# Layer 1's grouped expert results scattered to their tokens' own places, and small POOL adds between scatters

## The chip, the cores and the metric

The kernel runs on one core of a Trainium2 chip, as one program with one launch. The metric is the device time of that program in microseconds, as the median of several runs. The engines are named as in the profile: PE is TensorE, DVE is VectorE, ACT is ScalarE, POOL is GpSimd, SP is SyncE. PEld are TensorE's weight loads, and PEq, POOLq, SPq the queues that hold register, branch, semaphore and DMA-issuing instructions.

## The reference

The input is x with 16 sequences of 256 tokens of 128 numbers (4096 tokens). Four layers follow one another. Each normalises x and adds two branches, a sequence mixer and an expert layer, to it:

```
x = x + L0_attn(xn) + L0_ffn(xn)   # selective scan (mamba); top-2 of 16 experts, capacity 512
x = x + L1_attn(xn) + L1_ffn(xn)   # causal attention, 16 heads; top-2 of 9 gated experts
x = x + L2_attn(xn) + L2_ffn(xn)   # attention with low-rank terms; dense experts
x = x + L3_attn(xn) + L3_ffn(xn)   # gated attention unit; top-1 of 8 experts, capacity
```

In layer 0's experts one is zero, one copies, two give a constant vector, and twelve are two-layer networks:

```
combined = (gathered * w[:, None]).reshape(N, TOP_K, Hd).sum(axis=1)
out = combined / jnp.where(gate_sums > 0, gate_sums, 1.0)
```

Layer 0's mixer ends in `y @ W_out + b_out`, and layer 1's in `out @ Wo.T + bo`; these are the two biases that are spoken of below. In layer 1's experts every token's two results are weighted and summed:

```
for e in range(e_tot):
    h = jax.nn.silu(x_flat @ ew1[e].T) * (x_flat @ ew3[e].T)
    out = out + cw[:, e:e + 1] * (h @ ew2[e].T)
```

## The kernel before

Tokens lie in 32 tiles of 128 (partitions are tokens); `g.x` is the running sum, `g.xn` the normalised rows and `g.xn_t` their transpose. `g.xn_row` is the buffer of `g.xn` with two more columns in each row of 130, ID and WEIGHT. The program is a chain of sections; each ends with a barrier of all engines and the clearing of its semaphores (`section`, L67). Inside one, every engine runs a list of instructions written out by hand, in order, and waits on semaphores. An instruction that waits holds all that stand behind it on its engine.

**Layer 0, front** (`mamba_front`, L361). TensorE projects and convolves batch by batch (L489, L493); among them stand `chunk(ch)` (L461, L462) and `steps(ch)` (L472). DVE's `take(ch)` (L561, L562) copies a chunk's result for `steps`, and `give(ch)` (L567) takes the result of `steps`; `finish(ch)` (L574) closes a chunk with ACT's exponent and logarithm. Ahead of `take(0)` DVE adds `b_out` to all of `g.x` (L585); between the chunks it adds the two constant experts' vectors, weighted by `const_w`, tile by tile (`add_consts`, L579, 64 instructions). POOL scatters the rows to their experts' places in `disp`, one tile and choice at a time (`scatter_choice`, L1039): 56 of 64 in the front, 8 in the scan, with a new iota of the places (`mark_choice`, L1031) between the first choice and the second, after all 32 scatters of the first have landed.

**Layer 0, scan** (`mamba_scan`, L612). Per unit (256 of them) DVE runs a scan step (L974) and a product (L981). POOL makes the scan's inputs, `bu` (the view calls it xn_t, L782), up to six ahead, from B rows that SP loads. The twelve experts run beside it, one per 6 steps (12 units): tokens are loaded to `exin`, TensorE computes, DVE's `take_result(e)` (L995) writes `eyo`, and POOL scatters it back with four indirect stores (`give_back`, L768). `take_result(e)` waits until the four stores of expert e - 1 have landed, as there is one `eyo`.

**Layer 1** (`layer1` L1428, `attention` L2061, `grouped` L1269). After routing, POOL scatters 64 times (32 tiles, two choices, L1020) into `disp1`, each pair gated by steps of the projections or the attention, with 16 bias adds of 256 columns in one block after the 17th tile (L2240). TensorE runs attention steps up to MID (6 of 16 sequences). SP then loads the first tokens (`first_tokens`, L1286), and the grouped stage runs 72 tiles of 128 rows: transpose (L1309), up (L1319), transposes (L1329), down (L1340), DVE's copy to `yo` (L1403), and POOL's plain store to `ybuf1` (L1418), in the grouped order. Two token buffers are used. After it the attention goes on; POOL gathers each token's two results (64 gathers, L2261) and DVE adds them with their weights to `g.x` (`sum_rows`, 64 instructions, L2504), spread over the remaining steps. DVE's add of an attention block's output is L2536.

## Time and profile before

| | before |
|---|---|
| runs, median (lowest to highest) | 1788.49 us (1786.56 to 1794.72) |
| the profiled execution, its span | 1789.07 us, 1787.3 us |
| mean granted TensorE clock | 0.928 |
| PE, PEld busy | 1489.1 us (83%), 917.6 us (51%) |
| DVE, ACT, POOL busy | 1286.8 us (72%), 942.6 us (53%), 806.4 us (45%) |

The stages, in us from the span's start: loads, norm and routing to 66; layer 0's front to 161 (its routing runs beside it at first); its scan to 692; layer 1's norm and routing to 736, projections and six sequences of attention to 868, grouped experts 877 to 1047, the rest of the attention to 1182; layer 2 to 1544, layer 3 to 1787. A busy share is over the whole span; what a change is worth in a stage is read from that stage's own rows. In the timelines a row begins with its start and its duration, `x16` stands for so many instructions in a row, and the bracket gives the engine's idle time ahead of it and what ended it.

### The profile page before, as it was taken

The page shows a single profiled execution, that of the slowest core. Times are in us where ns is not written, and L with a number is a line of the kernel's source. Part 1 is how long each engine was busy: PE and PEld are TensorE (multiplying, and loading weights), DVE is VectorE, ACT ScalarE, POOL GpSimd, SP SyncE. Part 2 cuts the span into 40 slices and gives each one's busy share as a digit, 9 for nine tenths or more (in the row PEclk, how much of TensorE's full clock was granted, in tenths as well). Part 3 has the DMA queues.
Part 4 walks back from the last instruction along what each step waited for, and adds up shares of the span by engine and source line. Part 5 has one row for each costly group of instructions (what it writes and reads, how often), then busy time and mean ns, then how long its engine had stood idle before and what let it go on. Part 6 is the DMA issues. An engine that isn't in the chain of part 4 may idle for free. (4 is left out here: it accounts for less than half of the span.)

```text
span 1787.3 us, 32127 instructions
## 1 busy us (share of the span) xinstructions
PE 1489.1 (83%) x11190; PEld 917.6 (51%) x11190; DVE 1286.8 (72%) x2331; ACT 942.6 (53%) x1777; POOL 806.4 (45%) x814
## 2 busy tenths in 40 slices
PE   5994688888977877569799999955889999877997
PEld 5771244444432325346577776632345444556886
DVE  7735999899999997876444469868743899565335
ACT  1235577777756742535444456635654677533442
POOL 1477888788886761575122245522400000047341
PEclk9996999999999997869899999976899999779999
DMA  4523977776767753565312136306431242221223
GB/s 144 158 72 68 196 173 174 175 191 174 172 152 203 178 150 113 220 180 115 62 57 60 57 63 104 64 13 189 83 67 48 38 73 39 81 85 53 78 81 100
DMA packets 194334, 201.26 MB, mean 113 GB/s; under 512 B 23127, under 2 KB 143218, under 8 KB 193920
## 3 DMA queue, kind: packets, MB, share of 16 engines
q1 hardware_dynamic: 181816, 177.19, 41.6%
q0 software_dynamic: 12288, 21.98, 4.5%
q8 instruction: 93, 1.52, 0.4%
q14 instruction: 65, 0.53, 0.1%
q10 hardware_dynamic: 72, 0.03, 0.0%
HBM read 144.37 MB, written 57.34 MB: 113 GB/s over the span
## 5 line engine op out<-in xcount | busy, mean ns | idle before, releaser
L782 POOL TENSOR_TENSOR xn_t<-scan_b_rows,scan_du 128x512 f32<-128x512 f32 x256 | 326.2, 1291 | 96.2 <-DMA scan_b_rows<-states 60.5
L806 PE MATMUL banks<-scan_hc,ident 128*128 128x512 f32 x512 | 284.8, 645 | 81.7 <-DVE scan_hc L981 80.9
L974 DVE TENSOR_TENSOR_SCAN banks<-banks,xn_t 128x512 f32<-128x512 f32 x256 | 312.7, 1222 | 21.6 <-POOL xn_t L782 18.9
L2426 ACT ACTIVATE att_pr<-banks 128x768 f32<-128x768 f32 (+1 forms) x256 | 234.2, 916 | 122.0 <-PE banks L2318 70.4
L806 PEld LDWEIGHTS banks<-scan_hc,ident 128*128 128x128 f32 x512 | 84.4, 196 | 227.7 <-DVE scan_hc L981 205.9
L908 ACT ACTIVATE banks<-delta,scan_exp_centre,a_neg 128x510 f32<-128x510 f32 x256 | 198.6, 776 | 0.3
L981 DVE TENSOR_TENSOR scan_hc<-banks,scan_c_rows 128x512 f32<-128x512 f32 x256 | 176.9, 691 | 8.8
L2471 DVE TENSOR_REDUCE att_mb<-banks 128x4 f32<-128x1024 f32 x128 | 153.8, 1221 | 17.8 <-PE banks L2285 12.5
L2334 PE MATMUL banks<-att_pr,att_vx 128*32 128x256 f32 (+1 forms) x2048 | 153.0, 372 | 5.0 <-ACT att_ot L2431 3.5
L2467 DVE TENSOR_REDUCE att_mb<-banks 128x6 f32<-128x768 f32 x128 | 121.6, 956 | 33.0 <-PE banks L2292 30.4
L2285 PE MATMUL banks<-att_ks,att_qs 48*128 48x256 bf16 (+1 forms) x1024 | 110.4, 273 | 41.6 <-DMA att_ks<-k_parts 36.3
L1600 POOL IOTA xn_tok<- 128x32 int32 x1 | 0.2, 193 | 302.2 <-POOLq L77 302.2
L907 ACT COPY banks<-zeros 128x2 f32<-128x2 f32 x256 | 40.7, 159 | 158.5 <-DVE scan_hc L981 147.9
L2310 PE MATMUL banks<-att_qs,att_ks 50*128 50x256 bf16 (+1 forms) x1024 | 107.9, 267 | 12.2 <-DMA att_qs<-att_mt 10.6
L1418 POOL DMA_DIRECT2D ybuf<-att_yo x72 | 38.8, 539 | 153.8 <-DVE att_yo L1403 150.3
L1039 POOL DMA_INDIRECT disp<-xn_tok,places x64 | 84.3, 1317 | 44.4 <-DVEq L1207 25.3
L1319 PE MATMUL banks<-grouped_w,att_xt 128*128 x288 | 99.5, 469 | 0.5 <-DVE att_xt L1385 0.3
L1368 ACT ACTIVATE att_a<-banks 128x352 f32<-128x352 f32 x72 | 33.4, 464 | 106.1 <-PE banks L1319 106.1
L1020 POOL DMA_INDIRECT disp<-xn_tok,places x64 | 64.9, 1015 | 52.4 <-ACT att_pr L2426 16.0
L1385 DVE COPY att_xt<-banks 128x128 f32<-128x128 f32 x72 | 20.9, 291 | 80.1 <-PE banks L1309 80.1
L2285 PEld LDWEIGHTS banks<-att_ks,att_qs 48*128 48x128 bf16 x1024 | 48.1, 98 | 59.3 <-issue 25.8
L2310 PEld LDWEIGHTS banks<-att_qs,att_ks 50*128 50x128 bf16 x1024 | 39.8, 95 | 66.6 <-issue 38.2
(385 smaller groups left out, 3202.3 us busy)
## 6 DMA issues: line engine op xcount, KB each, us to landing
scan_b_rows<-states SPq DMA_DIRECT2D x128, 256.0 KB, 5.4
scan_c_rows<-states SPq DMA_DIRECT2D x128, 256.0 KB, 4.5
scan_ew<-f_packed SPq DMA_DIRECT2D x12, 578.0 KB, 5.4
q_parts<-att_p_parts SPq DMA_DIRECT2D x16, 384.0 KB, 3.8
k_parts<-att_p_parts SPq DMA_DIRECT2D x16, 384.0 KB, 5.5
att_qs<-q_parts SPq DMA_DIRECT2D x64, 96.0 KB
att_ks<-k_parts SPq DMA_DIRECT2D x64, 96.0 KB
gau_ew<-f_packed SPq DMA_DIRECT2D x8, 578.0 KB
```

The source lines that it names most:

```text
L782: nc.gpsimd.tensor_tensor(bu[:, i % AHEAD], b_rows[:, q % HELD], du[:, b % 2, c], ALU.mult).then_inc(s.bu_made, 1)
L806: nc.tensor.matmul(g.ps[:, Y_BANK[c], :], g.ident[:], hc[:, i % RING], start=False, stop=(q % DS == DS - 1)).then_inc(s.sum_done, 1)
L908: nc.scalar.activation(inner(g.ps[:, DA + i % RING, :]), inner(delta[:, c, span(b)]), ACT.Exp, scale=a_neg[:, c, n:n + 1], bias=exp_centre ...
L974: v.tensor_tensor_scan(states, states, bu[:, i % AHEAD], 0.0, ALU.mult, ALU.add).then_inc(s.scan_done, 1)
L981: v.tensor_tensor(hc[:, i % RING], states, c_rows[:, q % HELD], ALU.mult).then_inc(s.hc_ready, 1)
L1319: ins = nc.tensor.matmul(g.ps[:, 4 * p + 1 + m, 0:H1], xt[:, p, :], rows(w13[:, bass.ds(expert[j], 1), m * H1:(m + 1) * H1]), start=True, ...
L2285: ins = nc.tensor.matmul(g.ps[:, 2 * m_slot(i) + half, lo:hi], qs[rows_of, p, j, q * P:(q + 1) * P], ks[rows_of, p, j, 0:hi - lo], start=T ...
L2310: ins = nc.tensor.matmul(g.ps[:, 2 * s_slot(i) + half, k * T:k * T + T - q0], ks[rows_of, p, j, k * P:(k + 1) * P], qs[rows_of, p, j, q0:T ...
L2334: ins = nc.tensor.matmul(g.ps[r * 32:(r + 1) * 32, O_BANK, q0:T], vx[:, b % 2, k, 4 * jg + r, :], pr[:, i % RING, half, k * T:k * T + T - q0],
L2426: nc.scalar.activation(pr[:, i % RING], g.ps[:, at:at + 2, 0:W], ACT.Exp, scale=scale).then_inc(s.p_ready, 1)
L2467: v.tensor_reduce(mb[:, b % 2, j, :].rearrange("p (g n) -> p g n", g=2), g.ps[:, at:at + 2, 0:W].rearrange("p g (n k) -> p g n k", k=P), A ...
L2471: v.tensor_reduce(mb[:, b % 2, j, :], g.ps[:, at:at + 2, :].rearrange("p g (n k) -> p (g n) k", k=T), AX_X, ALU.max).then_inc(s.m_taken, 1)
```

## The change

- **Layer 0, front:** DVE no longer adds to `g.x`. It makes `near` (32 tiles), the two weighted constants plus `b_out`, in 64 instructions in one run ahead of `take(0)`. POOL adds `near` to `g.x` in 64 half-tile pieces (128x64), one after each scatter and the last eight behind them.
- **Layer 0, scan:** `eyo` has two buffers, with a semaphore for each; `take_result(e)` waits for the stores of expert e - 2.
- **Layer 1, scatter:** the rows go out with ID (place of the result, choice times 4096 plus token) and WEIGHT, 130 columns. POOL writes these (`mark_rows`: an iota and a copy) for the first choice, and again for the second after the first 32 scatters have landed; all tiles of the first choice go before the second. The bias is added in 32 adds of 128 columns, one after each of 32 scatters.
- **Layer 1, grouped:** eight token buffers; DVE multiplies a result by its row's WEIGHT as it copies it; POOL stores it by an indirect store to the row's ID.
- **Layer 1, sums:** `ybuf1` is in token order, so 16 plain loads (4 tiles each) take the place of the 64 gathers, and 32 POOL adds (two tiles, 256 columns, each) that of DVE's 64 sums: first the two results, then onto `g.x`, one every second attention step.
- The waits for `biased` and `combined` are counted accordingly; layer 2 has the same bias adds as before.

```diff
@@ mamba_front, POOL @@
-    for i in range(SCATTERED_IN_FRONT):
-        pool.wait_ge(s.act_done, min(BATCH, 3 + i // 2))
-        for n in (2 * i, 2 * i + 1):
-            if n == NT:
-                pool.wait_ge(scattered, NT * 16)
-                mark_choice(nc, g, s.marked, 1)
-                pool.wait_ge(s.marked, 2)
-            scatter_choice(nc, pool, scattered, disp, g, r, n)
+    def add_near(n):
+        i, half = divmod(n, 2)
+        to = slice(half * D // 2, (half + 1) * D // 2)
+        if half == 0:
+            pool.wait_ge(s.const_made, NT + i + 1)
+        nc.gpsimd.tensor_tensor(g.x[:, i, to], g.x[:, i, to], near[:, i, to], ALU.add).then_inc(s.biased, 1)
+    for n in range(2 * SCATTERED_IN_FRONT):
+        if n == NT:
+            pool.wait_ge(scattered, NT * 16)
+            mark_choice(nc, g, s.marked, 1)
+            pool.wait_ge(s.marked, 2)
+        pool.wait_ge(s.act_done, min(BATCH, 3 + n // 4))
+        scatter_choice(nc, pool, scattered, disp, g, r, n)
+        add_near(n)
+    for n in range(2 * SCATTERED_IN_FRONT, 2 * NT):
+        add_near(n)
...
@@ mamba_front, DVE @@
-def add_consts(j, tiles):
+def make_near(j, tiles):
-        nc.vector.scalar_tensor_tensor(out=g.x[:, i, :], in0=consts[:, j, :], scalar=r.const_w[:, j, i:i + 1],
-                                       in1=g.x[:, i, :], op0=ALU.mult,
-                                       op1=ALU.add).then_inc(s.const_added, 1)
+        nc.vector.scalar_tensor_tensor(out=near[:, i, :], in0=consts[:, j, :], scalar=r.const_w[:, j, i:i + 1],
+                                       in1=near[:, i, :] if j else b_out[:], op0=ALU.mult,
+                                       op1=ALU.add).then_inc(s.const_made, 1)
-nc.vector.tensor_tensor(g.x[:], g.x[:], b_out[:, None, :].to_broadcast([P, NT, D]),
-                        ALU.add).then_inc(s.biased, 1)
-dve.wait_ge(s.biased, 1)
+for j in range(2):
+    if j:
+        dve.wait_ge(s.const_made, NT)
+    make_near(j, range(NT))
-    if ch == 3:
-        dve.wait_ge(s.const_added, NT)
-    add_consts((ch - 1) // 2, range((ch - 1) % 2 * NT // 2, ((ch - 1) % 2 + 1) * NT // 2))
...
@@ mamba_scan, SP @@
-        sp.wait_ge(s.stored, (e - HELD_X + 1) * CT * 16)
+        sp.wait_ge(stored[e % 2], ((e - HELD_X) // 2 + 1) * CT * 16)
...
@@ mamba_scan, POOL @@
-    pool.indirect_dma_start(ybuf, bass.IndirectOffsetOnAxis(ap=place, axis=0), eyo[:, i, :], None,
-                            bounds_check=ybuf.shape[0] - 1, oob_is_err=False).then_inc(s.stored, 16)
+    pool.indirect_dma_start(ybuf, bass.IndirectOffsetOnAxis(ap=place, axis=0), eyo[:, e % 2, i, :], None,
+                            bounds_check=ybuf.shape[0] - 1, oob_is_err=False).then_inc(stored[e % 2], 16)
...
@@ mamba_scan, DVE @@
-    if e >= 1:
-        dve.wait_ge(s.stored, e * CT * 16)
-    v.tensor_tensor(eyo[:], g.ps[:, E1_BANK, :].rearrange("p (t d) -> p t d", d=D),
+    if e >= 2:
+        dve.wait_ge(stored[e % 2], e // 2 * CT * 16)
+    v.tensor_tensor(eyo[:, e % 2], g.ps[:, E1_BANK, :].rearrange("p (t d) -> p t d", d=D),
...
@@ grouped @@
-xin = sb("xin", [P, 2, D])
+xin = sb("xin", [P, AHEAD1, ROW])
-x_in, stored = (s.x_in0, s.x_in1), (s.stored0, s.stored1)
+x_in = (s.x_in0, s.x_in1, s.x_in2, s.x_in3, s.x_in4, s.x_in5, s.x_in6, s.x_in7)
+stored = (s.stored0, s.stored1)
-    sp.dma_start(xin[:, j % 2, :], disp[j * P:(j + 1) * P, :]).then_inc(x_in[j % 2], 16)
+    sp.dma_start(xin[:, j % AHEAD1, :], disp[j * P:(j + 1) * P, :]).then_inc(x_in[j % AHEAD1], 16)
-    for j in range(2):
+    for j in range(AHEAD1):
-    for j in range(2, NJ):
-        sp.wait_ge(s.turned, j - 1)
+    for j in range(AHEAD1, NJ):
+        sp.wait_ge(stored[j % 2], ((j - AHEAD1) // 2 + 1) * 16)
...
-    nc.vector.tensor_copy(yo[:, p, :], g.ps[:, 4 * p, P:2 * P]).then_inc(s.y_out, 1)
+    nc.vector.tensor_scalar(yo[:, p, :], g.ps[:, 4 * p, P:2 * P], xin[:, j % AHEAD1, WEIGHT:WEIGHT + 1], None,
+                            ALU.mult).then_inc(s.y_out, 1)
...
-        pool.dma_start(ybuf[j * P:(j + 1) * P, :], yo[:, j % 2, :]).then_inc(stored[j % 2], 16)
+        pool.indirect_dma_start(ybuf, bass.IndirectOffsetOnAxis(ap=xin[:, j % AHEAD1, ID:ID + 1].bitcast(I32), axis=0),
+                                yo[:, j % 2, :], None, bounds_check=2 * N - 1,
+                                oob_is_err=False).then_inc(stored[j % 2], 16)
...
@@ attention, POOL @@
-    def add_bias():
+    def add_bias(i):
+        nc.gpsimd.tensor_tensor(g.x[:, i, :], g.x[:, i, :], bo_s[:], ALU.add).then_inc(s.biased, 1)
+    def mark(k):
+        if k:
+            pool.wait_ge(r.scattered, k * NT * 16)
+        mark_rows(nc, g, s.marked, k, r.w[:, k, :])
+        pool.wait_ge(s.marked, 2 * k + 2)
+    def load_results(j):
+        tiles = slice(j * GRP, (j + 1) * GRP)
+        for k in range(2):
+            pool.dma_start(result_rows[k][:, tiles, :], ybuf[k * N:(k + 1) * N, :].rearrange(
+                "(t p) d -> p t d", p=P)[:, tiles, :]).then_inc(gathered[j], 16)
+    def add_results(n, j, piece):
+        both, h = divmod(piece, 2)
+        tiles = slice(j * GRP + h * QT, j * GRP + (h + 1) * QT)
+        if both == 0:
+            pool.wait_ge(gathered[j], 32)
+            nc.gpsimd.tensor_tensor(result_rows[0][:, tiles, :], result_rows[0][:, tiles, :],
+                                    result_rows[1][:, tiles, :], ALU.add).then_inc(s.paired, 1)
+        else:
+            pool.wait_ge(s.paired, 2 * n + h + 1)
+            if j < FIRST_GRP:
+                pool.wait_ge(s.out_done, 2 * j + h + 1)
+            nc.gpsimd.tensor_tensor(g.x[:, tiles, :], g.x[:, tiles, :], result_rows[0][:, tiles, :],
+                                    ALU.add).then_inc(s.combined, 1)
+    if dense:
-                                    bo_s[:, None, :].to_broadcast([P, 2, D]), ALU.add).then_inc(s.biased, 1)
-    if dense:
-        add_bias()
+                                    bo_s[:, None, :].to_broadcast([P, 2, D]), ALU.add).then_inc(s.biased, 2)
-        for i in range(NT):
-            if 1 <= i < NCH:
-                pool.wait_ge(s.p_low, i)
-            elif NCH <= i < NCH + LEAD // 3:
-                pool.wait_ge(s.m_taken, 3 * (i - NCH + 1))
-            elif i >= NCH + LEAD // 3:
-                pool.wait_ge(s.p_ready, 2 * (i - NCH - LEAD // 3) + 1)
-            scatter(nc, pool, r.scattered, g.xn, disp, r, 2, range(i, i + 1))
-            if i == NCH:
-                add_bias()
+        for n in range(2 * NT):
+            i, (k, tile) = n // 2, divmod(n, NT)
+            if n % 2 == 0:
+                if 1 <= i < NCH:
+                    pool.wait_ge(s.p_low, i)
+                elif NCH <= i < NCH + LEAD // 3:
+                    pool.wait_ge(s.m_taken, 3 * (i - NCH + 1))
+                elif i >= NCH + LEAD // 3:
+                    pool.wait_ge(s.p_ready, 2 * (i - NCH - LEAD // 3) + 1)
+            if tile == 0:
+                mark(k)
+            if n == 2 * NCH:
+                pool.wait_ge(s.w_in, 64)
+            pool.indirect_dma_start(disp, bass.IndirectOffsetOnAxis(ap=r.scat_i[:, k, tile:tile + 1], axis=0),
+                                    g.xn_row[:, tile, :], None, bounds_check=disp.shape[0] - 1,
+                                    oob_is_err=False).then_inc(r.scattered, 16)
+            if 2 * NCH <= n < 2 * NCH + NT:
+                add_bias(n - 2 * NCH)
-        for n in range(2 * NT):
-            i, k = divmod(n, 2)
-            pool.wait_ge(s.s_ready, fetch_step(n))
-            pool.indirect_dma_start(gathered_rows[k][:, i, :], None, ybuf,
-                                    bass.IndirectOffsetOnAxis(ap=r.rows_i[:, k, i:i + 1], axis=0),
-                                    bounds_check=ybuf.shape[0] - 1,
-                                    oob_is_err=False).then_inc(gathered[i // GRP], 16)
+        order = [*range(FIRST_GRP, NGRP), *range(FIRST_GRP)]
+        load_results(order[0])
+        pool.wait_ge(s.biased, NT)
+        for n, j in enumerate(order):
+            for piece in range(4):
+                pool.wait_ge(s.p_ready, MID + 3 + 8 * n + 2 * piece)
+                if piece == 0 and n + 1 < NGRP:
+                    load_results(order[n + 1])
+                add_results(n, j, piece)
...
@@ attention, DVE @@
-def sum_rows(n):
-    i, k = divmod(n, 2)
-    dve.wait_ge(gathered[i // GRP], 2 * GRP * 16)
-    if n >= 1:
-        dve.wait_ge(s.combined, n)
-    v.scalar_tensor_tensor(out=g.x[:, i, :], in0=gathered_rows[k][:, i, :], scalar=r.w[:, k, i:i + 1],
-                           in1=g.x[:, i, :], op0=ALU.mult, op1=ALU.add).then_inc(s.combined, 1)
-sums = 0
...
-                        if b == 1:
-                            dve.wait_ge(s.biased, NT // 2)
-                        if sums:
-                            dve.wait_ge(s.combined, sums)
+                        dve.wait_ge(s.biased, QT * b)
+                        if moe and b - 1 >= 2 * FIRST_GRP:
+                            dve.wait_ge(s.combined, b - 2 * FIRST_GRP)
-                    for n in due_sums(step):
-                        dve.wait_ge(s.out_done, b if j >= OUT else b - 1)
-                        sum_rows(n)
-                        sums += 1
-                for n in last_sums():
-                    dve.wait_ge(s.out_done, BATCH)
-                    sum_rows(n)
```

## Rows read from the trace of the kernel before

**Rows 1.** windows view, by stage: busy us of each engine (instructions), granted clock, DMA

```profile
core 0: us, PE busy (x) PEld busy (x) DVE busy (x) ACT busy (x) POOL busy (x), PEclk, DMA share, GB/s
66.00:125.00 59.00, 59.00 (x228) 41.58 (x228) 36.98 (x96) 17.22 (x32) 48.01 (x33) 1.00 0.21 66
...
166.00:692.00 526.00, 422.41 (x1332) 194.25 (x1332) 488.21 (x540) 341.85 (x700) 402.02 (x329) 0.96 0.72 169
885.00:1048.00 163.00, 162.28 (x1017) 128.85 (x1016) 77.84 (x211) 69.82 (x214) 38.82 (x72) 1.00 0.19 57
1062.00:1150.00 88.00, 87.23 (x1856) 60.30 (x1848) 79.13 (x167) 55.55 (x95) 47.79 (x48) 1.00 0.58 90
...
877.00:883.00 6.00, 5.51 (x11) 3.15 (x12) 1.01 (x3) 0.46 (x1) 0.00 (x0) 0.51 0.08 22
```

**Rows 2.** timeline of DVE in layer 0's front: start, us, line, operation

```profile
68.83 4.43 DVE L585 TENSOR_TENSOR x_tok<-x_tok,front_b_out 128x4096 f32<-128x4096 f32 x1
...
73.99 0.69 DVE L561 COPY front_dtx<-banks 128x512 f32<-128x512 f32 x1 [0.73 <-PE banks L462]
...
75.20 4.27 DVE L579 SCALAR_TENSOR_TENSOR x_tok<-front_consts,const_w,x_tok 128x128 f32<-128x128 f32 x16
...
156.62 1.22 DVE L574 SCALAR_TENSOR_TENSOR delta<-delta,front_e 128x1024 f32<-128x1024 f32 x1
```

**Rows 3.** timeline of POOL, layer 0's front and the scan's first instruction

```profile
69.01 5.10 POOL L1039 DMA_INDIRECT disp<-xn_tok,places  x1 [0.30 <-issue]
...
75.69 4.63 POOL L1039 DMA_INDIRECT disp<-xn_tok,places  x1 [0.30 <-issue]
...
124.81 0.18 POOL L1031 IOTA xn_tok<- 128x32 int32 x1 [1.29 <-DMA disp<-xn_tok,places]
...
144.95 2.60 POOL L1039 DMA_INDIRECT disp<-xn_tok,places  x1 [0.30 <-issue]
...
147.86 3.28 POOL L1039 DMA_INDIRECT disp<-xn_tok,places  x1 [0.30 <-issue]
...
155.88 1.59 POOL L1039 DMA_INDIRECT disp<-xn_tok,places  x1 [0.30 <-issue]
...
160.32 0.97 POOL L1039 DMA_INDIRECT disp<-xn_tok,places  x1 [0.30 <-issue]
...
166.81 0.10 POOL L758 MEMSET scan_exp_centre<- 128x1 f32 x1 [5.52 <-POOLq L77]
```

**Rows 4.** timeline of TensorE: the front's `steps(0)`; the first grouped tile of layer 1

```profile
78.19 1.88 PE L472 MATMUL banks<-front_dtx,front_w_dt 128*128 128x512 f32 x4
...
877.16 0.69 PE L1309 MATMUL banks<-ident,att_xin 128*128 128x128 f32 x2 [9.34 <-DMA att_xin<-disp]
```

**Rows 5.** groups by line, POOL, whole run: busy us, mean ns; idle before, releasers

```profile
L782 POOL TENSOR_TENSOR xn_t<-scan_b_rows,scan_du 128x512 f32<-128x512 f32 x256 | 326.2, 1291 | 96.2 <-DMA scan_b_rows<-states 60.5 <-DVE banks L974 34.2
...
L1418 POOL DMA_DIRECT2D ybuf<-att_yo x72 | 38.8, 539 | 153.8 <-DVE att_yo L1403 150.3 <-issue 3.5
```

**Rows 6.** timeline of POOL in layer 3: an add and the scatter behind it

```profile
1601.42 0.43 POOL L1610 TENSOR_TENSOR x_tok<-x_tok,xn_tok 128x128 f32<-128x128 f32 x1
1602.02 0.99 POOL L1607 DMA_INDIRECT disp<-xn_tok,places  x1 [0.17 <-issue]
```

**Rows 7.** waits (us in total, times, longest): scan's DVE; TensorE, 1048 to 1182

```profile
DVE scan_eyo L995 <- DMA ybuf<-scan_eyo,scan_exin: 9.4, 5, 5.1
...
PE banks L2358 <- DVE att_on L2496: 1.4, 3, 0.7
```

**Rows 8.** timeline of DVE: the first instruction of layer 2

```profile
1183.97 6.28 DVE L208 BATCH_NORM_STATS2 norm_stats<-x_tok 128x6 f32<-128x128 f32 x32 [1.57 <-PEq L77]
```

**Rows 9.** timelines of POOL and SP's queue: layer 1's last scatter, first tokens

```profile
854.37 0.97 POOL L1020 DMA_INDIRECT disp<-xn_tok,places  x1 [0.30 <-issue]
...
871.33 28.03 SPq L1283 DMA_DIRECT2D att_xin<-disp  x12
```

**Rows 10.** timeline of DVE in layer 1, during POOL's block of bias adds

```profile
775.04 0.60 DVE L2485 CAST att_m<-att_m 128x32 bf16<-128x32 f32 x1
```

More of the change, by code:

```diff
@@ L35 @@
 TILES1 = (2 * N + E1 * (P - 1)) // P
+AHEAD1 = 8
 E2, F2 = 8, 512
@@ L370, in mamba_front @@
     with section(nc, "front", *ROUTE, "xz_ready", "gate_ready", "gate_out0", "gate_out1", "act_done", "biased",
-                 "marked", "const_added", "b_out_in", "rows_set", "delta_in", "dt_ready", "dtx_done", "z_ready", "zb_done", "bc_done",
+                 "marked", "const_made", "b_out_in", "rows_set", "delta_in", "dt_ready", "dtx_done", "z_ready", "zb_done", "bc_done",
                  "bc_out0", "bc_out1", "abs_done", "exp_done", "ln_done", "delta_done", "neg_a") as s:
@@ L375, in mamba_front @@
         consts = s.sb("consts", [P, 2, D])
+        near = s.sb("near", [P, NT, D])
         w_dt_in = s.sb("w_dt_in", [P, P])
@@ L636, in mamba_scan @@
                  "gate_in", "b_in0", "b_in1", "b_in2", "b_in3", "c_in0", "c_in1", "c_in2", "c_in3", "ew_in0", "ew_in1", "ex_in0", "ex_in1", "ex_in2", "ex_in3", "turned", "xt_ready", "h_ready",
-                 "act_done", "y_ready", "y_out", "stored", "weighted", "joined", "x_taken") as s:
+                 "act_done", "y_ready", "y_out", "stored0", "stored1", "weighted", "joined", "x_taken") as s:
         a_neg, d_col, w_out = f.a_neg, f.d_col, f.w_out
@@ L650, in mamba_scan @@
         eht = s.sb("eht", [P, FC, CAP0])
-        eyo = s.sb("eyo", [P, CT, D])
+        eyo = s.sb("eyo", [P, 2, CT, D])
         free = g.xn_t[:].rearrange("p (k t) -> p k t", t=TT)
@@ L654, in mamba_scan @@
         gb = g.xn[:].rearrange("p (j k i) d -> p j k i d", j=SLOTS, k=2)
-        rows_in = s.sems[:NGRP]
+        rows_in, stored = s.sems[:NGRP], (s.stored0, s.stored1)
         join_bank = (E0_BANK, E1_BANK)
@@ L746, in _ @@
                     if q == Q_LOAD:
-                        sp.wait_ge(s.stored, NE * CT * 16)
+                        for p in range(2):
+                            sp.wait_ge(stored[p], NE // 2 * CT * 16)
                         for j in range(SLOTS):
@@ L1305, in transpose @@
                 return
-            pe.wait_ge(x_in[j % 2], (j // 2 + 1) * 16)
+            pe.wait_ge(x_in[j % AHEAD1], (j // AHEAD1 + 1) * 16)
             if j >= 4:
                 pe.wait_ge(s.y_out, j - 3)
-            nc.tensor.transpose(g.ps[:, 4 * (j % 2), 0:P], xin[:, j % 2, :], g.ident[:]).then_inc(s.turned, 1)
+            nc.tensor.transpose(g.ps[:, 4 * (j % 2), 0:P], xin[:, j % AHEAD1, 0:D], g.ident[:]).then_inc(s.turned, 1)
         def up(j):
@@ L1436, in layer1 @@
         r.tile_e = c.enter_context(nc.sbuf_tensor("tile_e", [1, TILES1], I32))
-        disp = nc.dram_tensor("disp1", (TILES1 * P, D), F32, kind="Internal").ap()
-        ybuf = nc.dram_tensor("ybuf1", (TILES1 * P, D), F32, kind="Internal").ap()
+        disp = nc.dram_tensor("disp1", (TILES1 * P, ROW), F32, kind="Internal").ap()
+        ybuf = nc.dram_tensor("ybuf1", (2 * N, D), F32, kind="Internal").ap()
         qp = nc.dram_tensor("q1_parts", (3, D, N), BF16, kind="Internal").ap()
@@ L2080, in attention @@
     NGRP = NT // GRP
+    FIRST_GRP = MID // PAIRS // 2
     NCH = N // 512
@@ L2083, in attention @@
     if moe:
-        names += ["x_in0", "x_in1", "turned", "xt_ready", "ab_ready", "a_ready", "h_ready", "ht_turned", "ht_ready",
+        names += [f"x_in{j}" for j in range(AHEAD1)] + ["marked", "paired", "turned", "xt_ready", "ab_ready", "a_ready", "h_ready", "ht_turned", "ht_ready",
                   "y_ready", "y_out", "stored0", "stored1", "combined"]
@@ L2173, in attention @@
             gb = s.sb("gb", [P, NT, D])
-            gathered_rows = (g.xn, gb)
+            result_rows = (g.xn, gb)
             job = moe(s, s.sb)
@@ L2177, in attention @@
             job = dense(s, s.sb)
-        def fetch_step(n):
-            return MID + 1 + n * 9 // 8
-        def due_sums(step):
-            if not moe:
-                return []
-            n = step - (fetch_step(2 * GRP - 1) + 5)
-            j, i = divmod(n, 9)
-            if 0 <= j < NGRP and i < 2 * GRP:
-                return [j * 2 * GRP + i]
-            return []
-        def last_sums():
-            return range(sum(len(due_sums(step)) for step in steps), 2 * NT) if moe else []
         def m_slot(i):
```

## The prediction

> **What bounds the kernel now.** I read the windows view first, one stretch per stage, and looked for the engine that is busy nearly all the time. Three of the four stretches that the change touches are bound by TensorE: the first part of layer 0's front (59.00 of 59 us), the grouped experts of layer 1 (162.28 of 163) and the attention behind them (87.23 of 88). The fourth, layer 0's scan, is bound by DVE (488.21 of 526) [rows 1]. So work taken off DVE or POOL in the three pays only where TensorE waits for it, and the scan pays for whatever its DVE waits for. Then I read the timelines of DVE and POOL in the front, where both change, to see what ends last there. DVE's last step ends at 156.62 + 1.22 = 157.84 [rows 2], POOL's last scatter at 160.32 + 0.97 = 161.29, and the scan's first POOL instruction starts 5.52 us after that [rows 3]. POOL's scatters end the front. Last I read the waits of the scan and of layer 1.
>
> **The front of layer 0.** Before, DVE adds the bias in one instruction of 4.43 us at 68.83, and later 64 constant steps, in four runs of 16 (the first, 4.27 us at 75.20, so 0.267 each) between the chunks of the projection [rows 2]. After, all 64 steps (into `near`) come in one run where the bias add stood. It ends at 68.83 + 64 x 0.267 = 85.9. Three things hang on this.
>
> First, TensorE. Its `steps(0)` ran at 78.19 [rows 4] and needs DVE's `take(0)`, which now follows the run: 85.9 plus that step's copy (0.69 at 73.99 [rows 2]) is about 86.7. TensorE stands for 8.5 us in a stretch where it had no idle time. The nearest row for what follows such a stop is in layer 1: after 9.34 us without work [rows 4] the granted clock of 877 to 883 was 0.51, the lower of its two levels (1.2 of 2.4 GHz), with 5.51 us busy [rows 1]; at full clock that work is about 5.51 x 0.51 = 2.8 us, so 2.7 were lost. The chain TensorE, ACT, DVE thus ends some 8.5 + 2.7 = 11.2 us later, at about 169. The 17.1 us that DVE saves behind it buy nothing, as TensorE set the pace there.
>
> Second, POOL's waiting. `add_near(0)` stands behind scatter 0 in POOL's order and waits for step 33 of DVE's run (68.83 + 33 x 0.267 = 77.6). Queued behind that wait are the other 55 scatters and the 63 other adds. From 77.6 to 85.9 the add and DVE's steps compete: both read two operands from SBUF. The rows show how POOL fares beside such work: the scatter at 69.01 took 5.10 us beside the bias add, the one at 75.69 took 4.63 beside a run of 16 steps, against 0.97 alone [rows 2, 3]. It didn't get in between two steps of the run. So I let POOL resume at 85.9. The Trainium skill ("SBUF — State Buffer", section "Who interferes with whom") says that DVE and GpSimd share a port pair which whoever issues first holds for the whole instruction, and so for one instruction, not for a run; it also says that a tensor_tensor left the generation of DMA descriptors alone. The trace disagrees with the second by the 5.10 us. By the first, POOL would slip in after any step; that is a rival below.
>
> Third, POOL's own load. After, a half-tile add (128x64) follows each scatter. No such size is in the trace. The groups give 1291 ns for 512 columns [rows 5] and the timeline 0.43 us for 128 [rows 6], so 2.2 ns a column and about 0.29 us for 64. In layer 3, add, issue and scatter follow one another as 0.43 + 0.17 + 0.99 [rows 6], 1.60 with the small gaps; with the shorter add 1.46. From 85.9 + 0.3: 55 x 1.46 = 80.3, to 166.5. The change of choice in the middle cost about 2 (1.29 waiting, 0.18 for the iota, then the signal) [rows 3], as before. Near the end DVE's `finish` steps, which read two SBUF operands, stretched five scatters between 144.95 and 157.5 by 5.2 us together (the first took 2.60, the longest 3.28, the last 1.59) [rows 3]; they move later with the chain and still meet scatters. The last scatter ends at 166.5 + 2 + 5.2 = 173.7, against 161.29: **+12.4**. The stalls beside DVE's old runs no longer occur and are left out of this sum. Eight last adds of 0.3 us follow; they lie in the 5.52 us that pass anyway between the last scatter and the scan, if those are the scatters' way to memory (at layer 2's start the same step took 1.57 [rows 8]). Bounds: at the top the pair costs the full 1.60 and the tail of adds isn't hidden: 12.4 + 7.7 - some overlap with fewer `finish` stalls, about +17. At the bottom POOL gets ahead and the DVE chain ends the front: 169 + 1.6 = 170.6 against 166.8, so +4. I take +12.5, as the POOL rows beside DVE runs are of this very stretch.
>
> **The scan of layer 0.** `eyo` gets two buffers, and each half its own semaphore. Before, DVE waited 9.4 us in 5 times for the scatter of the expert before [rows 7]. After, it waits for the expert before that, 12 more units (some 22 us) ago, so the wait goes. What is late next: the products that POOL makes from the B rows. POOL's order and SP's wait (which still holds the loads behind the same landings) are unchanged, and POOL has up to six products in hand. Bounds 0 to -9.4; I take **-9**, because DVE is the engine that is busy throughout.
>
> **Layer 1, scatters.** Each row carries its place and weight. Two markings are added (iota and copy, under 1 us, and at the second a wait for 32 landings, about 2, behind which the 32 later scatters queue), and the 16 bias adds in one block become 32 smaller ones between scatters. All of it is gated by attention steps; the last scatter starts at 854.37, and the first tokens are loaded at 871.33, behind other loads on SP [rows 9]. 16 us of cover: nothing. Were it gone, each us late would hold the grouped stage. The fill of the expert buffer with blank rows grows by two columns in 128 and stands where it stood; I cost it at nothing, up to +1 if its landing is the last thing of the norm's section.
>
> **Layer 1, grouped stage.** 72 stores of 539 ns [rows 5] become indirect ones of about 0.99 [rows 6]: 32 us more POOL time, where the store line sat idle for 153.8 us [rows 5] and TensorE sets the pitch of 163 / 71 = 2.3 us. Hidden but for the last tile, +0.5 (to +2). Eight token buffers change no wait of TensorE: it has 0.7 us idle. The 9.34 us ahead of the first token is set by SP's queue and stays.
>
> **Layer 1, attention behind it.** 64 sums leave DVE, 64 gathers leave POOL; 16 plain loads and 32 adds of 128x256 (0.43 + 128 x 0.0022 = 0.7 us, 23 us in all) come to POOL. TensorE has 0.77 us idle in 88, with the sums running [rows 1], and waited 1.4 us for DVE's `att_on` at the main line in the whole stretch [rows 7]: gain at most 1.5. Against it, a small DVE cast took 0.60 us beside POOL's adds [rows 10]; were all of that lost to TensorE at every fifth of the 32 adds, it would be +4. I take +0.5 here, so **+1** for layer 1 (-1.5 to +5). Layers 2 and 3 keep their work.
>
> **Sum.** The profiled execution took 1789.07 (span 1787.3), 0.6 above the median of 1788.49. 1789.1 + 12.5 - 9 + 1 = 1793.6, so **1794**.
>
> **Rivals.**
> (a) POOL gets in between DVE's steps. For it: DVE's run is of separate instructions. Against: the 4.63 us scatter. Then five pairs are done by 85.9 and the front loses +4 to +6: 1789 + 5 - 9 + 1 = **1786**. The Trainium skill's section named above, on the lock that is held for one instruction, would have it so.
> (b) Slower: the scan's gain doesn't come. DVE, no longer held, catches up with POOL, whose products wait for B rows behind SP's unchanged wait; the stall moves from `scan_eyo` to the scan step. Against it: POOL has six products in hand, so it decides only where POOL is less than three ahead when the stall would have begun. Price: 1789 + 12.5 - 0 + 1 = **1803**, and 1807 with the front's upper bound.
> (c) Faster: (a), with TensorE's clock not falling at its stop, so that the front's chain ends at 157.84 + 8.5 + 1.6 = 167.9 (+1.1 against 166.8), the whole stall of the scan gone, and all the idle time that TensorE shows in the attention (0.77 of 88 us, so 1.2 in the 134 there) gone too: 1789.1 + 1.1 - 9.4 - 1.2 = **1779.6**, at the edge of what can be told. Against it: the 0.51 of [rows 1] behind a stop of this length.
> (d) The change doesn't do what it says, the wait on the landing staying where it was: as (b).
>
> **How the numbers follow.** A measurement of this kernel can tell about 0.5% (8.9 us) from no change: faster is below 1779.5, slower above 1797.4. Forecast 0.47 (1789 to 1799, of which 0.11 lies above the line), (a) 0.18, (b) with (d) 0.25, (c) and what I haven't seen on its side 0.10. Same: 0.36 + 0.18 = 0.54; slower 0.11 + 0.25 = 0.36; faster 0.10. The range 1782 to 1806 holds (a), the forecast and most of (b).
>
> **What would show it.** In the profile after: one DVE run to about 86 in the front, a TensorE wait of 8 to 9 us on `front_dtx` ahead of `steps(0)` and a lower clock behind it; POOL's second scatter at about 86 and its last at 173 (right) or under 168 (rival a); the scan's first POOL instruction at about 179; no `scan_eyo` wait on DMA, and a scan shorter by 9 (forecast) or new waits on `xn_t` (rival b); in layer 1 the same 2.3 us pitch and the attention's end within 2 us of before, counted from its start. I would be wrong most easily on how POOL and DVE share the front, and on whether the 5.52 us is the scatters' way to memory.

## The result and the profile after

The changed kernel took 1794.04 us in the median of 42 runs (1785.03 to 1801.80), the kernel before 1788.30 (1777.25 to 1799.38): a ratio of 1.0025 with a 95% interval of 1.0014 to 1.0036, so 2.5 to 6.4 us slower. 1794 was forecast.

The profiled execution of the changed kernel took 1798.84 us (span 1797.0), 4.8 above its median; that of before lay 0.6 above its own. So the stages of this one profile show more than the median does, and layer 1, whose length differs by 3 us and more between profiles of the same code, is taken over all of them below. By stages, from the first instructions of the next stage:

| us | before | after | difference |
|---|---|---|---|
| to the scan's first POOL instruction | 166.81 | 178.94 | +12.1 |
| the scan, to layer 1's first DVE instruction | 527.2 | 518.6 | -8.6 |
| layer 1, to layer 2's first DVE instruction | 490.0 | 496.1 | +6.1 |
| layers 2 and 3 | 603.3 | 603.4 | 0 |

The two rows between, of before (the timeline of DVE, start and duration first):

```profile
693.99 0.23 DVE L204 TENSOR_SCALAR norm_centre<-ident 128x128 f32<-128x128 f32 x1 [7.25 <-PEq L77]
```

and the timeline of DVE of the changed kernel, which answers to it and to [rows 8]:

```profile
697.54 0.23 DVE L205 TENSOR_SCALAR norm_centre<-ident 128x128 f32<-128x128 f32 x1 [7.28 <-PEq L78]
...
1193.62 6.28 DVE L209 BATCH_NORM_STATS2 norm_stats<-x_tok 128x6 f32<-128x128 f32 x32 [1.63 <-PEq L78]
```

**The front.** The timeline of DVE after, where [rows 2] was:

```profile
68.28 8.49 DVE L590 SCALAR_TENSOR_TENSOR front_near<-front_consts,const_w,front_b_out 128x128 f32<-128x128 f32 x32 [0.16 <-DVE w L1240]
76.81 9.63 DVE L590 SCALAR_TENSOR_TENSOR front_near<-front_consts,const_w,front_near 128x128 f32<-128x128 f32 x32
86.36 0.68 DVE L572 COPY front_dtx<-banks 128x512 f32<-128x512 f32 x1
```

The steps of the first constant take the 8.49 us that 32 x 0.267 gave. Those of the second take 9.63 us, 1.1 more, from the time when POOL begins to add. `take(0)` follows at 86.36. The timeline of POOL, where [rows 3] was:

```profile
65.71 1.15 POOL L1049 DMA_INDIRECT disp<-xn_tok,places  x1 [24.71 <-DVEq L1217]
77.25 0.35 POOL L447 TENSOR_TENSOR x_tok<-x_tok,front_near 128x64 f32<-128x64 f32 x1 [10.39 <-DVE front_near L590]
77.95 0.99 POOL L1049 DMA_INDIRECT disp<-xn_tok,places  x1 [0.36 <-issue]
78.97 0.33 POOL L447 TENSOR_TENSOR x_tok<-x_tok,front_near 128x64 f32<-128x64 f32 x1
...
156.19 3.41 POOL L1049 DMA_INDIRECT disp<-xn_tok,places  x1 [0.17 <-issue]
159.63 2.87 POOL L447 TENSOR_TENSOR x_tok<-x_tok,front_near 128x64 f32<-128x64 f32 x1
...
168.99 1.87 POOL L1049 DMA_INDIRECT disp<-xn_tok,places  x1 [0.16 <-issue]
170.88 2.51 POOL L447 TENSOR_TENSOR x_tok<-x_tok,front_near 128x64 f32<-128x64 f32 x9
178.94 0.10 POOL L768 MEMSET scan_exp_centre<- 128x1 f32 x1 [5.54 <-POOLq L78]
```

POOL stands from 66.86 to 77.25, waiting for the first tile of `near`. Then, beside DVE's run, its add takes 0.35 us and the scatter behind it 0.99: it is not held to the run's end at 86.4. Each pair of add and scatter takes 1.51. Beside the `finish` steps scatters and adds are stretched (3.41, 2.87), as scatters were before. The last scatter ends at 170.86, nine adds at 173.39, and 5.54 us later the scan begins. The timeline of TensorE, where [rows 4] was, and the windows view (columns as in [rows 1]):

```profile
87.09 3.78 PE L483 MATMUL banks<-front_dtx,front_w_dt 128*128 128x512 f32 x4 [8.67 <-DVE front_dtx L572]
...
98.27 1.88 PE L483 MATMUL banks<-front_dtx,front_w_dt 128*128 128x512 f32 x4
```

```profile
core 0: us, PE busy (x) PEld busy (x) DVE busy (x) ACT busy (x) POOL busy (x), PEclk, DMA share, GB/s
...
78.00:87.00 9.00, 0.42 (x2) 0.02 (x1) 9.00 (x31) 1.33 (x3) 7.95 (x12) 0.78 0.17 56
87.00:95.00 8.00, 7.91 (x13) 3.06 (x14) 3.07 (x6) 1.06 (x1) 7.01 (x11) 0.61 0.11 34
```

It waits 8.67 us for `take(0)`. The granted clock was 0.61 of 87 to 95 (1.00 in the same stretch before), so it stood for most of it at the lower of its two levels. From `steps(0)` to the next `steps` (L483) 11.18 us pass, where the same matmuls took 8.05 before (78.19 to 86.24): 3.1 us lost. DVE's chain then ends at 170.00, 3.4 us before POOL's; its last step:

```profile
168.79 1.21 DVE L585 SCALAR_TENSOR_TENSOR delta<-delta,front_e 128x1024 f32<-128x1024 f32 x1
```

**The scan.** The waits of DVE, where the first line of [rows 7] was:

```profile
DVE banks L984 <- POOL xn_t L792: 18.6, 5, 14.0
DVE banks L984 <- ACT banks L918: 1.9, 2, 1.6
DVE scan_eyo L1005 <- PE banks L859: 0.8, 2, 0.4
DVE scan_yg L999 <- PE banks L816: 0.6, 1, 0.6
```

No wait of `scan_eyo` on a landing is left, and the waits on POOL's products are 18.6 us in 5, most of it the 14.0 at the start, against 18.9 in 6 before. What else DVE waited for comes to 3.3 us, 1.2 more than before; so nearly all of the 9.4 is gained.

**Layer 1.** In the grouped stage DVE now waits for the landing of its stores, and TensorE for DVE at the end (waits of the changed kernel, us in total, times, longest):

```profile
DVE att_yo L1414 <- DMA ybuf<-att_yo,att_xin: 5.7, 6, 1.4
...
PE banks L2346 <- DVE att_yo L1414: 1.5, 1, 1.5
```

Before, TensorE waited 0.6 there. In the attention behind it a block without such a wait takes 13.02 to 13.08 us from its first `att_ot` transpose (L2387) to the next block's, where it took 13.03 to 13.18 with the sums on DVE: what left DVE is worth at most 0.16 a block. But in two blocks (13.54 and 14.45 us) POOL's adds fall on DVE's small steps; the timelines of POOL, DVE and TensorE in the worse one:

```profile
1116.18 1.33 POOL L2256 TENSOR_TENSOR xn_tok<-xn_tok,att_gb 128x256 f32<-128x256 f32 x2
```

```profile
1102.68 0.19 DVE L2521 CAST att_m<-att_m 128x32 bf16<-128x32 f32 x1
...
1115.71 0.56 DVE L2521 CAST att_m<-att_m 128x32 bf16<-128x32 f32 x1
...
1116.30 1.27 DVE L2522 TENSOR_TENSOR att_m<-att_m 128x32 bf16<-128x32 f32 x1
```

```profile
1118.12 0.44 PE L2394 MATMUL banks<-ident,att_on 128*128 128x128 f32 x2 [1.44 <-DVE att_on L2532]
```

The cast L2521 takes 0.56 us (0.19 in the block at 1102), the subtraction behind it 1.27, both until POOL's two adds end, and TensorE stands 1.44 us for the result.

### The profile page after: what moved, and what is told of

Its sections match the earlier page's. It is cut to its first block and busy times, and to the rows that moved or that the text cites. A ratio compares the mean times of both kernels' runs of the same rounds, so it can differ in the third digit from the quotient of the medians.

```text
span 1797.0 us, 32108 instructions
## 1 busy us (share of the span) xinstructions
PE 1495.4 (83%) x11190; PEld 919.9 (51%) x11190; DVE 1272.6 (71%) x2266; ACT 943.6 (53%) x1777; POOL 819.1 (46%) x882
## 5 line engine op out<-in xcount | busy, mean ns | idle before, releaser
L984 DVE TENSOR_TENSOR_SCAN banks<-banks,xn_t 128x512 f32<-128x512 f32 x256 | 312.8, 1222 | 22.1 <-POOL xn_t L792 18.6
L1430 POOL DMA_INDIRECT ybuf<-att_yo,att_xin x72 | 69.8, 970 | 126.4 <-DVE att_yo L1414 123.9
L1049 POOL DMA_INDIRECT disp<-xn_tok,places x64 | 67.8, 1059 | 36.5 <-DVEq L1217 24.7
L2286 POOL DMA_INDIRECT disp<-xn_tok,places x64 | 65.7, 1026 | 33.0 <-issue 12.9
```

The costliest lines, as they stand in the source:

```text
L984: v.tensor_tensor_scan(states, states, bu[:, i % AHEAD], 0.0, ALU.mult, ALU.add).then_inc(s.scan_done, 1)
```

## The experiments

Timed ratios are to the kernel before on the same chip, with 95% intervals. Lengths of stages are from the profiles.

**e1_scan_only: the two halves of eyo alone.** In the kernel before:

```diff
-        eyo = s.sb("eyo", [P, CT, D])
+        eyo = s.sb("eyo", [P, 2, CT, D])
...
-                    if e >= 1:
-                        dve.wait_ge(s.stored, e * CT * 16)
+                    if e >= 2:
+                        dve.wait_ge(stored[e % 2], e // 2 * CT * 16)
```

> The kernel before with the two halves of eyo alone. Theory (the wait on the landing was pure loss): DVE's 9.4 us in 5 waits on the scatter's landing go and nothing takes their place, so the scan is 8 to 9.4 us shorter and the time 1779 to 1780.5, a ratio of 0.995. Rival (the stall moves to POOL's products and their B rows): DVE's wait on xn_t behind the first one grows by what is saved, and the ratio is 0.999 or more.

Measured: 1780.15 against 1789.39 us, a ratio of 0.994 (0.992 to 0.996). Its scan took 517.8 us (164.66 to 682.47), 9.4 less than before. DVE's waits on POOL's products behind the first one, where the rival had the stall go, came to 4.6 us against 4.8 before. The wait was pure loss, and the theory holds to its number.

**e2_front_only: the changed front alone** (the front's part of the change as it stands in the diff above).

> The kernel before with the changed front alone. Theory (the front's delay is passed on whole): the scan's first POOL instruction comes 12 us later, as in the changed kernel's profile (178.94 against 166.81), and the time grows by 12, a ratio of 1.0067. Rival (a later start lets transfers of the scan run ahead, so part is made up there): 1.004 or less, with a scan shorter than 527 us.

Measured: 1800.52 against 1789.39, a ratio of 1.0061 (1.0043 to 1.0079). The scan began at 177.50 and took 527.9 us, as long as before (527.2). The delay is passed on whole; nothing is made up. POOL's first add got in here as it did in the changed kernel (0.35 us, and DVE's second 32 steps took 9.65).

**e3_layer1_only: layer 1's changes alone** (the hunks of `grouped`, `layer1` and `attention`).

> The kernel before with the changes of layer 1 alone. Theory (the changed kernel's layer 1 is longer in itself: 2 us in the grouped stage by the landings of the indirect stores, 2 behind it where POOL's adds hold DVE's small steps, up to 2 ahead of it): plus 3 to 6 us, a ratio of 1.002 to 1.0035. Rival (what the one profile showed in layer 1 is the spread between runs): within 1 us, 0.9995 to 1.0005.

Measured: 1789.31 against 1789.39, a ratio of 1.0001 (0.9975 to 1.0028), which leaves both readings open; only its profile says more. Its layer 1 took 498.0 us, against 490.0.

**e4_take_first: what ends the front.** In the changed kernel:

```diff
-                for j in range(2):
-                    if j:
-                        dve.wait_ge(s.const_made, NT)
-                    make_near(j, range(NT))
+                make_near(0, range(NT))
                 dve.wait_ge(s.delta_in, 64)
                 take(0)
                 for ch in range(1, BESIDE):
+                    if ch == 1:
+                        dve.wait_ge(s.const_made, NT)
+                    if ch < 3:
+                        make_near(1, range((ch - 1) * NT // 2, ch * NT // 2))
                     give(ch - 1)
```

> The changed kernel, with take(0) between the two halves of DVE's run, and the second half in two runs between later chunks. TensorE's 8.67 us wait ahead of steps(0) and the low clock behind it go. Theory (POOL's order of 56 scatters and 64 adds ends the front): the scan still starts at 178 to 180, and the ratio to the kernel before stays at that of the changed one, 1.0025. Rival (the chain of TensorE, ACT and DVE ends it): the scan starts 8 to 11 us earlier, and the ratio is 0.997.

Measured: 1797.20 against 1789.39, a ratio of 1.0047 (1.0027 to 1.0068). TensorE's wait was gone, and the scan began no earlier but 4.6 us later, at 183.52. The timelines of POOL and of DVE:

```profile
78.84 4.03 POOL L447 TENSOR_TENSOR x_tok<-x_tok,front_near 128x64 f32<-128x64 f32 x1 [11.43 <-DVE front_near L590]
...
183.52 0.10 POOL L769 MEMSET scan_exp_centre<- 128x1 f32 x1 [5.54 <-POOLq L78]
```

```profile
78.42 4.27 DVE L590 SCALAR_TENSOR_TENSOR front_near<-front_consts,const_w,front_near 128x128 f32<-128x128 f32 x16
...
85.14 5.27 DVE L590 SCALAR_TENSOR_TENSOR front_near<-front_consts,const_w,front_near 128x128 f32<-128x128 f32 x16
```

DVE's chain ended at 157.92, 12 us earlier than in the changed kernel, and POOL's last add 20 us behind it. So POOL ends the front, as the theory had it. That it ends even later was not expected (from POOL's first scatter to the scan 117.3 us, where the changed kernel, e2 and e5 have 112.8 to 113.8). The first add began 1.6 us later, behind `take(0)`, and it stood out DVE's run of 16 (4.03 us, to 82.87; the run kept its 4.27), while beside the second run POOL went on and the run was stretched to 5.27.

**e5_late_adds: scatters without adds beside DVE's run.** In the changed kernel:

```diff
                     scatter_choice(nc, pool, scattered, disp, g, r, n)
-                    add_near(n)
+                    if 8 <= n < 16:
+                        add_near(2 * (n - 8))
+                        add_near(2 * (n - 8) + 1)
+                    elif n >= 16:
+                        add_near(n)
```

> The changed kernel, with POOL's adds beginning only after the ninth scatter (two each after scatters 8 to 15, so nothing else changes), so that scatters without adds run beside DVE's run of 64 steps (68.3 to 86). Theory (it was the add that broke into DVE's run; a scatter alone waits a run out, as in the kernel before): one scatter takes over 8 us, up to the end of the run, and DVE's run keeps its 17.0 us. Rival (steps that write near rather than the token buffer leave POOL alone): every scatter there takes 1.0 to 1.3 us.

A single run: 1790.63 us, which says nothing of its time, and the scan began at 178.99, as in the changed kernel. The timelines of POOL and of DVE:

```profile
69.26 1.01 POOL L1053 DMA_INDIRECT disp<-xn_tok,places  x1 [0.30 <-ACT u L548]
70.57 6.52 POOL L1053 DMA_INDIRECT disp<-xn_tok,places  x1 [0.30 <-issue]
77.40 1.13 POOL L1053 DMA_INDIRECT disp<-xn_tok,places  x1 [0.30 <-issue]
78.83 6.78 POOL L1053 DMA_INDIRECT disp<-xn_tok,places  x1 [0.30 <-issue]
```

```profile
67.77 8.49 DVE L594 SCALAR_TENSOR_TENSOR front_near<-front_consts,const_w,front_b_out 128x128 f32<-128x128 f32 x32 [0.16 <-DVE w L1244]
76.29 8.49 DVE L594 SCALAR_TENSOR_TENSOR front_near<-front_consts,const_w,front_near 128x128 f32<-128x128 f32 x32
```

Two scatters passed in the run's first microseconds (1.03 and 1.01); the next took 6.52, until DVE's short wait between the two halves (76.26 to 76.29) let it in; another passed, and the next took 6.78, until the run's end. The run kept its 8.49 + 8.49. So scatters alone can be kept out by `near` as they were by the token buffer, for two dozen steps at a time; with adds between them, in the changed kernel and in e2, they were not. The adds alone do not explain it, as the first add of e4 was kept out too. The expected single stall of over 8 us came as two of 6.5 to 6.8, parted by the one gap.

**e7_scan_l1 and e6_l1_four_yo: layer 1 as changed, and mended.** Both have the two halves of eyo and the front of before; e6 also:

```diff
-    yo = sb("yo", [P, 2, D])
+    yo = sb("yo", [P, 4, D])
...
-            if j >= 2:
-                dve.wait_ge(stored[p], j // 2 * 16)
+            if j >= 4:
+                dve.wait_ge(stored[j % 4], j // 4 * 16)
...
-                            if piece == 0 and n + 1 < NGRP:
-                                load_results(order[n + 1])
                             add_results(n, j, piece)
+                            if piece == 1 and n + 1 < NGRP:
+                                load_results(order[n + 1])
```

> The two halves of eyo and the changes of layer 1 as they are, without the changed front. Theory (layer 1's changes cost 2 to 6 us whatever stands ahead of it): ratio 0.9955 to 0.9975, against 0.994 for the scan's change alone. Rival (the 6 us seen in profiles are the profile's or the spread's): 0.994.

> The two halves of eyo and the changes of layer 1, without the changed front; in layer 1 also four yo buffers in place of two, and the loads of the next results behind an add instead of ahead of one. Theory (layer 1's extra time is the landing of the indirect stores, 2 us, and adds that loads push onto DVE's small steps, 2 us): no wait of DVE on the store's landing, TensorE's wait of 1.5 us at the end of the grouped stage back under 0.7, and a ratio of 0.9935 to 0.9945, equal to the scan's change alone. Rival (the extra time lies in the transfers ahead of the grouped stage): 0.9955 or more.

Measured: e7 1781.32 and e6 1780.62 against 1785.00, ratios of 0.9978 (0.9957 to 0.9999) and 0.9981 (0.9965 to 0.9997). The times don't tell the two apart, and both lie above e1's 0.994, which was taken on another chip. So the ratio expected of e6 missed, and lies on its rival's side. The profiles do tell them apart: layer 1 took 493.9 us in e7 and 489.9 in e6, where DVE no longer waited on a landing and TensorE's waits (us, times, longest) were:

```profile
PE banks L2386 <- DVE att_on L2524: 1.0, 2, 0.7
...
PE banks L2338 <- DVE att_yo L1406: 0.4, 1, 0.4
```

Over all profiles of this study layer 1 took 489.0 to 492.2 us in the six kernels with the old one (mean 490.3), 493.6 to 498.0 in the five with the changed one (mean 495.3), and 489.9 in both with the mended one (e6, e10). The first grouped tile came 182.3 to 184.9 us behind layer 1's first DVE instruction with the old layer 1 (mean 183.5), 185.4 to 187.2 with the changed one (185.9), and 184.2 and 185.4 with the mended one: of the 5.0 us between the means 2.4 lie ahead of the grouped stage, and e6 did not clearly mend them.

**e8_gaps: DVE's runs with gaps.** In e1's kernel, whose front is that of before:

```diff
                     for i in tiles:
+                        if i % 16 in (4, 8, 12):
+                            dve.wait_ge(s.const_added, j * NT + i)
                         nc.vector.scalar_tensor_tensor(out=g.x[:, i, :], in0=consts[:, j, :],
```

> The two halves of eyo with the front of the kernel before, whose four runs of 16 constant steps are broken by a wait of DVE for its own last step after every fourth. Theory (back-to-back steps keep POOL out until the run's end; at a gap it gets in): no scatter beside these runs takes over 2 us, POOL's last scatter in the front ends 8 us or more earlier, and the front ends with DVE, 1 to 4 us earlier: ratio 0.992 to 0.9935. Rival (a scatter waits until DVE has no more such steps queued): the long scatters stay and the ratio is 0.994 or more.

Measured: 1773.21 against 1785.00, a ratio of 0.9924 (0.9896 to 0.9953). The timelines of POOL and of DVE:

```profile
85.38 1.13 POOL L1042 DMA_INDIRECT disp<-xn_tok,places  x1 [0.30 <-issue]
...
143.19 0.97 POOL L1042 DMA_INDIRECT disp<-xn_tok,places  x1 [0.30 <-issue]
...
158.97 0.10 POOL L761 MEMSET scan_exp_centre<- 128x1 f32 x1 [14.81 <-POOLq L77]
```

```profile
75.42 4.66 DVE L581 SCALAR_TENSOR_TENSOR x_tok<-front_consts,const_w,x_tok 128x128 f32<-128x128 f32 x16
...
156.85 1.22 DVE L574 SCALAR_TENSOR_TENSOR delta<-delta,front_e 128x1024 f32<-128x1024 f32 x1
```

No scatter beside the four runs took over 1.13 us, a run took 4.66 in place of 4.27, and POOL's last scatter ended at 144.16, 17 us earlier than before: 12 by the stalls beside the four runs, and 5 as it was done before the `finish` steps began. The scan began at 158.97, 0.9 after DVE's last step (158.07) and 7.8 earlier than before: more than expected, as the 5.5 us that follow when POOL comes last are gone too. From POOL's first scatter to the scan the old front took 99.6 to 100.6 us in five profiles, this one 93.0 to 93.7 in three (e8, e10, e11).

**e9_best, e10_gaps_l1, e11_gaps_beside: on from there.** e11 is e8's kernel again; e10 adds e6's layer 1 to it; e9 in its place cuts the bias add into eight with a wait after each and sets `SCATTERED_IN_FRONT` to 31.

> The kernel of e8_gaps, beside the two others on one chip: ratio 0.991 to 0.994 if its gain holds there; 0.996 or more if the first figure was the spread.

> The kernel with the gaps and the two halves of eyo, with layer 1 as in e6_l1_four_yo (the scattered results, four yo buffers, later loads). Theory (with both losses mended the changed layer 1 is worth nothing either way): within 2 us of e11_gaps_beside. Rival (something ahead of the grouped stage still costs): 4 to 7 us more than e11_gaps_beside.

> The kernel with the gaps in DVE's runs and the two halves of eyo, with the bias add also cut into eight with a wait after each, and 62 of 64 scatters in the front in place of 56. Theory (POOL has 14.8 us of room before the scan starts; a pair of scatters costs the scan 1.1 us of DVE's time where it stands in it): no scatter over 2 us before 140, the scan starts within 1 us of 159, its DVE waits on POOL fall by 3 us or more, and the time is 3 to 4 us under that of e11_gaps_beside. Rival (the last scatters meet the finish steps and POOL ends the front again): the scan starts at 161 or later, and nothing is gained.

Measured against 1784.43: e11 1773.28, 0.9939 (0.9915 to 0.9963); e10 1771.28, 0.9920 (0.9891 to 0.9948); e9 1780.54, 0.9977 (0.9956 to 0.9997). e10 is within 2 us of e11, as expected: the mended layer 1 is worth nothing that can be told. This is the version with the lowest ratio, by it 14 us under the kernel before and some 19 under the changed one. e9 went the rival's way. The timeline of POOL at the end of its front:

```profile
143.86 3.31 POOL L1043 DMA_INDIRECT disp<-xn_tok,places  x1 [0.30 <-issue]
...
147.48 3.28 POOL L1043 DMA_INDIRECT disp<-xn_tok,places  x1 [0.30 <-issue]
...
155.49 1.59 POOL L1043 DMA_INDIRECT disp<-xn_tok,places  x1 [0.30 <-issue]
...
163.08 0.10 POOL L762 MEMSET scan_exp_centre<- 128x1 f32 x1 [6.00 <-POOLq L77]
```

The cut of the bias add did its part (no scatter beside it took over 1.36 us, against 5.10). But the last scatters met the `finish` steps, POOL ended the front again at 157.08, and the scan began 6.0 us later; the scan itself, with fewer scatters in it, took 522.7 us, 4.3 more than e8's; its DVE waited 6.8 us in 5 times for ACT's decay terms where e8's waited 1.3 once, and its waits on POOL's products behind the first did not fall by the 3 us expected (4.3 against 4.9). What held ACT was not tried.

## Where the prediction held, and which of its steps failed

The time and the sign came out as forecast, and so did the account in outline: the front costs more than the scan gains. Some steps inside it missed, and that the sum came out to the microsecond is in part luck.

- **The front's sum** was +12.5; the profile showed +12.1, and e2 alone 10.9 us (7.7 to 14.1). Two steps in it failed, and with two sizes they cancelled. The step "So I let POOL resume at 85.9" failed: POOL's adds got in at 77.25, as rival (a) had it. That was worth 8.6 us. Against it a pair took 1.51 us, not 1.46 (2.8 over 55); the `finish` steps stretched adds as well as scatters, 7.6 us together where 5.2 were taken; and the last adds, 2.5 us, were not hidden. So rival (a) had the mechanism, but not the price (+4 to +6): the second scatter, at 77.95, told for it, and the end of the last, 170.86, fell between the 173 and the 168 that were to tell.
- **"They lie in the 5.52 us ... if those are the scatters' way to memory"** failed. After an add as the last instruction 5.54 us passed again, and the adds' 2.5 us came on top. In e8, with POOL done 14.8 us ahead of the scan, it began 0.9 us after DVE's end. The 5.5 us follow POOL's last instruction, whichever it is (6.0 in e9); what passes in them stays open.
- **TensorE's stop** (8.5 forecast, 8.67 measured) and the lower clock behind it (2.7 against 3.1) were right, and so was it that POOL and not this chain ends the front: with the stop taken away in e4 DVE's chain ended 12 us earlier and the scan no earlier.
- **The scan**: -9 forecast, -8.6 in the profile, -9.4 in e1's. Rival (b), the stall moving to the B rows, fell: the waits on POOL's products did not grow in e1 or after.
- **Layer 1** was the mis-sized term: +1 forecast, with +5 as its upper bound; the profiles' means differ by 5.0, and that of the changed kernel by 6.1. Some half of the 5.0 lies from the first grouped tile on. There the step that failed is "Hidden but for the last tile, +0.5": with two `yo` buffers DVE waited 5.7 us for landings, and the end of the stage cost 1.5 in place of 0.6. The adds on DVE's small steps were foreseen as a bound (+4) and taken at 0.5; they raised TensorE's waits for `att_on` on this line from 1.4 to 3.0 us. e6 mended these two, and layer 1 came back to 489.9. The other half, 2.4 us, lies ahead of that tile, where the prediction put nothing ("16 us of cover: nothing"). Of it 0.6 is the wait for the first tokens: "the 9.34 us ahead of the first token ... stays" was 9.54 to 10.17 in the seven profiles with the changed loads and 9.08 to 9.60 in the six others; the cause of the rest stays open. What the changed layer 1 costs in runs without a profile is open too: e3 shows 0, and e7 lies some 0.4% above e1, on another chip, but so does e6, whose layer 1 is as short as the old one in its profile.

The 4.5 us of the 42 runs (by the ratio) agree with 10.9 for the front (e2), -10.7 for the scan (e1) and 5.0 for layer 1 (profiles), which is 5.2; with e3's 0 for layer 1 it is 0.2. The intervals, 3 to 5 us to either side for each run, hold both.

## What to carry to other kernels

Work that is moved to an in-order engine is paid for by everything that stands behind it there: 64 adds of 0.34 us made POOL's list some 16 us longer (a pair took 1.51 us where a scatter and its gap took 1.27, and the last adds 2.5), as much as the 16 of the stalls beside DVE that went with the change; what was lost on top is their first wait, which stopped 55 scatters for 10 us. Before moving DVE work to POOL to spare POOL its stalls, try gaps in DVE's run: one wait in four steps brought POOL's end 17 us forward and cost DVE 0.4 a run. And a single buffer behind a scattered store is a wait for the landing: two buffers gave the scan 9 us, and in the grouped stage the waits on the landing went with four.

## What the hardware showed that was not expected

DVE's steps with two operands in SBUF keep POOL out in more than one way. A scatter alone waited out up to 24 steps back to back (6.52 and 6.78 us in e5, 4.63 in [rows 3]) while the steps kept their pace of 0.265, though two got in at once in e5 (1.03 and 1.01); adds and the scatters between them went on beside the same steps (0.35 and 0.99 in the changed kernel) and 32 of these took 9.63 in place of 8.49; and in e4 an add, started 0.42 us into a run where that of the changed kernel started 0.44 into its own, waited 4.03. The Trainium skill ("SBUF — State Buffer", section "Who interferes with whom") has a lock held for the whole instruction by whoever issues first; the stalls end where DVE has a gap, which agrees, but they last over many instructions. What lets POOL in at one time and not at another stays open. Gaps did so throughout: with a wait of DVE on its own step after every fourth, every scatter beside the four runs of e8 passed in 1.13 us or less.

The scan began 5.5 us after POOL's last instruction in the front, a scatter or an add, also where DVE's chain ended 0.4 us behind it (e1, e6, e7; 6.0 in e9). In the three profiles where POOL had been done 14.7 to 14.8 us ahead of the scan it began 0.9 after DVE's last.
